# Gate and up of a feed-forward by seven block products for two batches, with the sums formed during attention

### Which function is being tuned?

```python
def _xattn(hidden_q, kv_c, ...):            # B=4 batches, S=512 rows, 16 heads, 64 keys per batch
    scores = einsum('bhsr,bhlr->bhsl', q_r, k_r)
    attn = softmax(scores, axis=-1)
    ...
    return ctx_lat.reshape(b, s, H * K) @ Wo.T

def _ffn(x, wq_gate, s_gate, wq_up, s_up, wq_down, s_down):   # DIM=512, HID=1408, int weights 0..63
    def _qlinear(x, wq, scale):
        W = (wq.astype(float32) - 128.0) * scale[:, None]
        return einsum('bsd,hd->bsh', x, W)
    gate = silu(_qlinear(x, wq_gate, s_gate))
    up = _qlinear(x, wq_up, s_up)
    return _qlinear(gate * up, wq_down, s_down)

x = x + tanh(g_xattn[0]) * _xattn(_layernorm(x), ctx, ...)
x = x + tanh(g_ffn[0]) * _ffn(_layernorm(x), ...)
```

### What does the change do?

Two batches are taken as the two halves of the columns, and the inner dimension of 512 as two halves, so that gate and up are a 2x2 block product made with seven products (Strassen's form by Winograd). The sums of weights s1, s2, s4 and one in place of a quarter of up's weights are formed by VectorE during attention; the sums of rows t1 to t4 are formed for each pair of tiles, split, and transposed by DMA with the plain quarters. After each block the seven products are added up on VectorE, ScalarE and GpSimd, each product in one PSUM bank of its own. The last tile's attention output stands ahead of the feed-forward, and the loading of the weight pieces is spread over periods 4 to 13. The loops over batches are unrolled into two pairs.

```diff
-PIECES_OF_PERIOD = {4 * m + m0 + k: (6 * m + 2 * k, 6 * m + 2 * k + 1)
-                    for m, m0 in ((0, 5), (1, 5), (2, 4)) for k in range(3)}
+PIECES_OF_PERIOD = {4: (0,), 5: (1, 2), 6: (3, 4), 7: (5, 6), 8: (7, 8), 9: (9, 10), 10: (11,),
+                    11: (12, 13), 12: (14, 15), 13: (16, 17)}
+DUOS = B // 2
+DUO = 2 * TPB
+HALF = D // 2
+QUARTER_W = 2 * HID
+OPERANDS = ("b22", "b11", "b21", "t1", "t2", "t3", "t4")
+ROWS_W = len(OPERANDS) * HALF
+OWN_W = 3 * HALF
+SUMS = ("s1", "s2", "s4")
...
-LAST_ATTENTION_AT = 1
...
+        def sum_block(name, c, j):
+            return sum_span(SUMS.index(name), c * HID + j * P)[0][:, 0:P]
...
+            def transpose_duo_rows(n, s):
+                sp.wait_ge((x2_hi_ready, x2_lo_ready)[s], 2 * n + 2)
+                if n < TPB:
+                    sp.wait_ge(attn_ready, DUO)
+                else:
+                    sp.wait_ge(p4_filled, n // TPB * JCH)
+                i = n % TPB
+                sp.dma_start_transpose(operand_blocks[:, 0:2 * len(OPERANDS), s, i * P:(i + 1) * P],
+                                       x2_rows[:, s * ROWS_W:(s + 1) * ROWS_W]).then_inc(x2_loaded[s], 16)
...
+            def second_part_of_duo_rows(n):
+                for k, (a, b, rows) in enumerate(((0, OWN_W, xn_both[:, HALF:]), (OWN_W, ROWS_W, x2_sums[:, :]))):
+                    pool.wait_ge(x2_hi_ready, 2 * n + k + 1)
+                    if n and k == 0:
+                        pool.wait_ge(x2_loaded[1], 16 * n)
+                    nc.gpsimd.tensor_tensor(lo_rows(a, b), rows, hi_rows(a, b), ALU.subtract).then_inc(x2_lo_ready, 1)
...
+            def second_parts_of_hidden(n):
+                for d in range(2):
+                    pool.wait_ge(h_hi_ready[d], n + 1)
+                    nc.gpsimd.tensor_tensor(h_part(d, 1, n % JCH), hid_sb[d][n % 2], h_part(d, 0, n % JCH),
+                                            ALU.subtract).then_inc(h_lo_ready[d], 1)
+            def duo(p):
+                for j in range(JCH):
+                    n = p * JCH + j
+                    if j:
+                        second_parts_of_hidden(n - 1)
+                    pool.wait_ge(u2_ready, n + 1)
+                    pool.wait_ge(p5_copied_again, n + 1)
+                    nc.gpsimd.tensor_tensor(gate2_sb, gate2_sb, u2_sb, ALU.add).then_inc(gate2_begun, 1)
+                    pool.wait_ge(u3_ready, n + 1)
+                    nc.gpsimd.tensor_tensor(hid_sb[1][n % 2], hid_sb[1][n % 2], u3_sb, ALU.add).then_inc(up2_ready, 1)
+                    if p == 0 and 2 <= j < 4 + NEWTONS:
+                        normalisation(X1, DUO, DUO, [j - 2])
+                    if p == 0 and j == JCH - 2:
+                        second_part_of_duo_rows(TPB)
+                second_parts_of_hidden(p * JCH + JCH - 1)
...
+            def duo_rows(n):
+                p, i = n // TPB, n % TPB
+                if i == 0:
+                    act.wait_ge(ln_ready, B + 1 + p)
+                if n == 0:
+                    act.wait_ge(x_lo_ready, NT)
+                else:
+                    act.wait_ge(x2_lo_ready, 2 * n)
+                    act.wait_ge(t_ready, n)
+                for k in range(2):
+                    normalise(xn[k], p * DUO + (1 - k) * TPB + i).then_inc(x2_norm_ready, 1)
+                if n:
+                    act.wait_ge(x2_loaded[0], 16 * n)
+                act.wait_ge(x2_norm_ready, 2 * n + 2)
+                nc.scalar.activation(hi_rows(0, OWN_W), xn_both[:, HALF:], ACT.Copy).then_inc(x2_hi_ready, 1)
+            def first_part_of_duo_sums(n):
+                act.wait_ge(t_ready, n + 1)
+                nc.scalar.activation(hi_rows(OWN_W, ROWS_W), x2_sums[:, :], ACT.Copy).then_inc(x2_hi_ready, 1)
...
+            def first_parts_of_hidden(n):
+                for d in range(2):
+                    act.wait_ge(hidden_ready[d], n + 1)
+                    nc.scalar.activation(h_part(d, 0, n % JCH), hid_sb[d][n % 2], ACT.Copy).then_inc(h_hi_ready[d], 1)
+            def duo(p):
                 for j in range(JCH):
-                    act.wait_ge(gate_filled, b * JCH + j + 1)
-                    nc.scalar.activation(sil[j % 2], gate_ps(j), ACT.Silu, scale=sg[:, j:j + 1]) \
-                        .then_inc(silu_ready, 1)
-                    act.wait_ge(hidden_ready, b * JCH + j + 1)
-                    nc.scalar.activation(h_part(0, j), hid[j % 2], ACT.Copy).then_inc(h_hi_ready, 1)
-                    if j in (1, 3) and not last:
-                        if j == 1:
-                            act.wait_ge(ln_ready, 5 if isinstance(b, int) and b == 0 else 6)
-                        i = j // 2
-                        rows(b * TPB + NT + TPB + i, b * TPB + TPB + i, i % 2)
-                if not last:
-                    for i in (2, 3):
-                        rows(b * TPB + NT + TPB + i, b * TPB + TPB + i, i % 2)
-            batch(0, False)
-            with act.Fori(1, B - 1) as b:
-                batch(b, False)
-            batch(B - 1, True)
+                    n = p * JCH + j
+                    act.wait_ge(p1_filled, n + 1)
+                    if n:
+                        act.wait_ge(gate1_ready, n)
+                    nc.scalar.activation(p1_sb, p1_ps, ACT.Copy).then_inc(p1_copied, 1)
+                    if j:
+                        first_parts_of_hidden(n - 1)
+                    act.wait_ge(p5_filled, n + 1)
+                    if n >= 2:
+                        act.wait_ge(h_lo_ready[1], n - 1)
+                    nc.scalar.activation(hid_sb[1][n % 2], p5_ps, ACT.Copy).then_inc(p5_copied, 1)
+                    act.wait_ge(p2_filled, n + 1)
+                    nc.scalar.activation(gate2_sb, p5_ps, ACT.Copy).then_inc(p5_copied_again, 1)
+                    if n == 0:
+                        act.wait_ge(ffn_scales_ready, 1)
+                    act.wait_ge(gate1_ready, n + 1)
+                    nc.scalar.activation(gate1_sb, gate1_sb, ACT.Silu, scale=sg[:, j:j + 1]).then_inc(silu_ready[0], 1)
+                    act.wait_ge(gate2_ready, n + 1)
+                    nc.scalar.activation(gate2_sb, gate2_sb, ACT.Silu, scale=sg[:, j:j + 1]).then_inc(silu_ready[1], 1)
+                    if p == 0 and j == JCH - 3:
+                        duo_rows(TPB)
+                    if p == 0 and j == JCH - 2:
+                        first_part_of_duo_sums(TPB)
+                first_parts_of_hidden(p * JCH + JCH - 1)
+            act.wait_ge(p_lo_ready, NT)
+            duo(0)
...
+            def sums_of_duo_rows(n):
+                dve.wait_ge(x2_norm_ready, 2 * n + 2)
+                if n:
+                    dve.wait_ge(x2_hi_ready, 2 * n)
+                    dve.wait_ge(x2_lo_ready, 2 * n)
+                nc.vector.tensor_tensor(row_of("t1"), b12_row, row_of("b11"), ALU.subtract).then_inc(t_step, 1)
+                nc.vector.tensor_tensor(row_of("t3"), row_of("b22"), b12_row, ALU.subtract).then_inc(t_step, 1)
+                dve.wait_ge(t_step, 3 * n + 2)
+                nc.vector.tensor_tensor(row_of("t2"), row_of("t3"), row_of("b11"), ALU.add).then_inc(t_step, 1)
+                dve.wait_ge(t_step, 3 * n + 3)
+                nc.vector.tensor_tensor(row_of("t4"), row_of("b21"), row_of("t2"), ALU.subtract).then_inc(t_ready, 1)
+            summed = [0]
+            def sum_of_weights(dst, one, other, op):
+                a = 0
+                while a < QUARTER_W:
+                    spans = [at_a(a) for at_a in (dst, one, other)]
+                    width = min([QUARTER_W - a] + [room for _, room in spans])
+                    out, in0, in1 = (span[:, 0:width] for span, _ in spans)
+                    nc.vector.tensor_tensor(out, in0, in1, op).then_inc(sums_step, 1)
+                    summed[0] += 1
+                    a += width
+                dve.wait_ge(sums_step, summed[0])
...
             statistics_of_period = {0: (4, 5, 6, 7), 4: (8, 9, 10, 11), 5: (12,), 6: (13,), 7: (14, 15)}
             for i in range(NT):
                 if i == NT - 1:
                     weight_maxima()
+                    residual(i - LAG - 1)
                 attention_scores(i)
-                if i == NT - 1:
-                    weight_flag()
-                if i > LAG:
+                if LAG < i < NT - 1:
                     residual(i - LAG - 1)
                 attention_sums(i)
                 if i == 0:
@@ -1010,10 +1247,23 @@
                     x_statistics(t)
                 for n in PIECES_OF_PERIOD.get(i, ()):
                     maximum_of_piece(n)
+                if i == NT - 1:
+                    weight_flag()
+                if i >= NT - TPB:
+                    sums_of_duo_rows(i - (NT - TPB))
+                if i == 10:
+                    dve.wait_ge(piece_cast, 2 * PPW)
+                    sum_of_weights(s1_of, a21, a22, ALU.add)
+                elif i == 11:
+                    sum_of_weights(s2_of, s1_of, a11, ALU.subtract)
+                elif i == 14:
```

(161 more changed lines are left out.)

306 lines of the change are left out of this document (195 added, 111 removed).

### Where does the old version spend its time?

How to read it: one execution, slowest core, us unless ns; L and a number is a source line. 1 busy time by engine, 2 the same in 40 slices (tenths; PEclk the granted TensorE clock), 3 DMA queues, 4 the chain that set the end, 5 groups by cost and what they waited for, 6 DMA issues and landing times.

```text
span 487.3 us, 6169 instructions
## 1 busy us (share of the span) xinstructions
PE 476.2 (98%) x2290; PEld 232.3 (48%) x2290; DVE 277.4 (57%) x398; ACT 212.7 (44%) x264; POOL 124.8 (26%) x175
## 2 busy tenths in 40 slices
PE   8979999989999999999999999999999999999997
PEld 5724388434444444444444444444444444444444
DVE  1666898773898867887874443243423443344433
ACT  2676967524447345456423433054411634024310
POOL 0000004167776566466530402000010101000000
PEclk9999999999999999999999999999999999999999
DMA  8994033854639749765550005100051002400001
GB/s 273 421 370 193 0 89 107 286 82 86 118 81 213 175 84 212 172 155 131 97 100 1 0 1 108 66 0 1 14 117 43 0 0 43 108 22 1 0 22 66
DMA packets 77610, 49.44 MB, mean 101 GB/s; under 512 B 69265, under 2 KB 69777, under 8 KB 76177
## 3 DMA queue, kind: packets, MB, share of 16 engines
q1 hardware_dynamic: 77296, 48.95, 37.5%
q10 hardware_dynamic: 288, 0.16, 0.1%
HBM read 28.13 MB, written 4.19 MB: 66 GB/s over the span
## 4 chain that ended last, share of the span: by engine, by line
PE 85%; ACT 6%; DMA 5%; issue 1%; SPq 1%; DVE 1%; POOL 0%; ACTq 0%; DVEq 0%
PE psum L1272 31%; PE psum L1244 17%; PE psum L1290 16%; PE psum L1229 15%; PE psum L1191 4%; DMA v_region<-in_wo 3%; ACT g_region L616 2%; PE psum L1141 1%; DMA work<-x_parts 1%; ACT v_region L638 1%; ACT g_region L676 1%; PE psum L1221 1%; PE psum L1117 1%; DVE v_region L830 1%; ACT work L660 0%
## 5 line engine op out<-in xcount | busy, mean ns | idle before, releaser
L1272 PE MATMUL psum<-x_parts,g_region 128*128 128x512 f16 x704 | 152.8, 379 | 0.0
L1272 PEld LDWEIGHTS psum<-x_parts,g_region 128*128 128x128 f16 x704 | 68.9, 98 | 83.2 <-issue 0.5
L533 POOL TENSOR_TENSOR x_parts<-work,x_parts 128x512 f16<-128x512 f32 x32 | 37.5, 1173 | 186.4 <-ACT x_parts L671 186.4
L1244 PE MATMUL psum<-v_region,work 128*128 (+1 forms) x384 | 85.2, 379 | 0.1
L1229 PE MATMUL psum<-g_region,work 128*128 (+1 forms) x360 | 80.0, 379 | 1.5 <-DMA work<-x_parts 1.5
L1290 PE MATMUL psum<-g_region 128*128 128x512 f16 (+1 forms) x374 | 76.7, 367 | 0.0
L1052 DVE SCALAR_TENSOR_TENSOR work<-psum,su,work 128x512 f32<-128x512 f32 x44 | 33.0, 750 | 60.4 <-PE psum L1272 58.4
L735 ACT ACTIVATE g_region<-work 128x512 f16<-128x512 f32 x44 | 27.7, 629 | 74.7 <-DVE work L1052 74.7
L1244 PEld LDWEIGHTS psum<-v_region,work 128*128 128x128 f16 x384 | 37.6, 98 | 45.5 <-issue 0.6
L732 ACT ACTIVATE work<-psum,sg 128x512 f32<-128x512 f32 x44 | 30.1, 685 | 60.2 <-PE psum L1272 60.2
L1229 PEld LDWEIGHTS psum<-g_region,work 128*128 128x128 f16 x360 | 35.1, 98 | 44.3 <-DMA work<-x_parts 2.0
(11 more groups left out here) (110 smaller groups left out, 404.9 us busy)
## 6 DMA issues: line engine op xcount, KB each, us to landing
work<-in_wffn SPq DMA_DIRECT2D x15, 512.0 KB, 4.0
x_res<-in_wq SPq DMA_DIRECT2D x4, 1024.0 KB, 17.0
out<-spare SPq DMA_DIRECT2D x15, 256.0 KB, 2.0
g_region<-in_wkcq SPq DMA_DIRECT2D x4, 768.0 KB, 15.0
v_region<-in_wo SPq DMA_DIRECT2D x3, 1024.0 KB, 13.7
x_res<-in_x SPq DMA_DIRECT2D x3, 1024.0 KB, 5.4
g_region<-in_wqr SPq DMA_DIRECT2D x4, 384.0 KB, 13.9
g_region<-in_wkckv SPq DMA_DIRECT2D x1, 1024.0 KB, 6.8
```

Source lines behind the costliest of these rows:

```text
L533: nc.gpsimd.tensor_tensor(x_rows[m][:, D:2 * D], xn[m], x_rows[m][:, 0:D], ALU.subtract) \
L1244: last = nc.tensor.matmul(out_ps(k), pt[:, m, sx, q, :], v_at(q, sy, b), start=q == 0 and sx + sy == 0, stop=q == PAIRS - 1 and sx == 1)
L1272: done = nc.tensor.matmul(ps, columns(w, m, c * HID + j * P, P), x2t[:, sx, c, :], start=c == 0 and (sx, w) == parts[0], stop=c == DCH - 1 ...
```

### How long did it take before?

| | us |
|---|---|
| median of 3 runs | 489.44 (488.84 to 490.75) |
| profiled execution, its own time | 489.18 |
| span of its trace | 487.3 |
| TensorE (PE) busy | 476.2 (98%) |
| VectorE (DVE) busy | 277.4 (57%) |
| ScalarE (ACT) busy | 212.7 (44%) |
| GpSimd (POOL) busy | 124.8 (26%) |
| TensorE in the chain that ended last | 85% of the span |

### Faster or slower?

Slower: a run takes 3.6% more time than it did.

The changed kernel takes 507.25 us (median of four runs, 507.06 to 507.97) against 490.09 us for the kernel before in the same comparison. The ratio is 1.0356, with a 95% interval of 1.0329 to 1.0383: slower by 17 us, where 481.5 us had been predicted. The spans of the two traces are 506.0 and 487.3 us, 18.7 us apart.

A forecast was written before the change was run, and what follows sets the result against it. TensorE's pace was taken as the feed-forward's time, with the added work's ring slightly longer per block. 489.4 - 18.8 (matmuls) + 7 (ring) + 4 (end of attention and turn) = 481.6 us; predicted 481.5 us, between 473 and 490.

The forecast's parts named there:

- The gain on TensorE: Gate and up: 616 matmuls in place of 704, so 88 x 0.213 = 18.8 us come off the path.
- I take 3 to 4 us for this: End of attention: VectorE falls behind and TensorE may wait for the last tile's softmax, transposes and fourth sum; 3 to 4 us.
- The turn between the pairs: Feed-forward, between the two pairs of batches: costs about 1 us.
- The length of a sum: VectorE during attention: four weight sums of 2816 columns, about 3.6 us each, called a bound.
- The ring: Feed-forward: closed path from one block's gate 2 to the next's; period 6.3 us instead of TensorE's 5.97.
- The give-back: Gate and up: the longer block period gives back 22 x 0.33 = 7 us of the gain.
- The way named for a slower result: Feed-forward: VectorE's traffic slows GpSimd, a block takes 6.9 us, attention's end adds 4: 495 us; slower at all: 0.14.

### Why was the prediction wrong?

The prediction had the kernel 8 us faster; it is 17 us slower. The main cause is that gate and up start 21.9 us late, since the work added ahead of them stands in the way of the last tiles of attention in the in-order queues of VectorE and SyncE; 3 to 4 us had been put down for it. (2.2 of the 21.9 us come from a fall of the clock and a longer wait at 32 us, among instructions that the change leaves alone.) The second is that the feed-forward became 3.2 us shorter, for which 12 us (18.8 less 7) had been put down.

**The gain on TensorE was right.** 88 matmuls fewer at one per 0.213 us, 18.8 us, was the claim; the chip takes 0.216 us each, so 19.0 us.

**"I take 3 to 4 us for this", the end of attention, is the step that failed.** The work was counted as columns at VectorE's rate (four weight sums of about 3.6 us) and set against its free time over a whole stretch. What counted was the order of the queues in one period. VectorE does its work in order, and the third sum stood in front of the weight maxima, a residual that TensorE's next tile waits for, and tile 15's softmax; that softmax began at 249.53 us, where it had begun at 235.28 us. SyncE's queue does its work in order too: the transposes stood behind the exchange of the maxima, which waited for VectorE, and tile 14's probabilities, split by 242.4 us, were issued for transposing 18 us later. With the third sum alone placed later, nothing removed, the kernel took 500.65 us instead of 507.25. With that, with the transposes ahead of the exchange, tile 12's residual ahead of the flag (the word in which VectorE writes, after the exchange, whether a weight is too large, and which TensorE reads) and tiles 14 and 15 ahead of TensorE's wait for the flag, it took 495.91 us, with gate and up 10.9 us earlier. With all sums left out, the products fed with plain weights and the old order kept it took 498.06 us, so the sums' work is not the whole of it. About 8 us of lateness remained after the four moves. The trace puts 4.6 us of waits in it down to the transposes; no run took those away, so that part is not shown. The turn between the pairs had been put at about 1 us, inside the same 4 us of the sum; around the first pair's down products alone TensorE waits 5.40 and 0.88 us.

**The length of a sum was the wrong kind of number.** About 3.6 us was called a bound, by the rate of 512 columns in 0.69 us (by which it is 3.8). It is no bound. The three instructions of that sum take 1.73 us when GpSimd is idle, and 7.05 us beside GpSimd, twice the bound. These are GpSimd's operations in the changed kernel during the 7.05 us, from 240.35 us on:

```profile
240.10 2.31 POOL L651 TENSOR_TENSOR spare<-work,spare 128x1024 f16<-128x1024 f32 x1 [1.21 <-ACT spare L836]
242.38 2.08 POOL L668 TENSOR_TENSOR x_rows<-work,x_rows 128x768 f16<-128x768 f32 x1
244.42 2.56 POOL L668 TENSOR_TENSOR x_rows<-x_sums,x_rows 128x1024 f16<-128x1024 f32 x1
```

and these are the durations (ns, least, median, largest) of the sum's instructions in this stretch, then in the kernel that has them placed later and the transposes ahead of the exchange:

```profile
L1206 DVE TENSOR_TENSOR g_region<-g_region x3: 2118/2469/2616, 240.3 to 244.9; 128x1024 f16<-128x1024 f16 x2, 128x768 f16<-128x768 f16 x1
```

```profile
L1206 DVE TENSOR_TENSOR g_region<-g_region x3: 554/660/685, 261.0 to 262.1; 128x1024 f16<-128x1024 f16 x2, 128x768 f16<-128x768 f16 x1
```

Beside GpSimd each instruction of VectorE takes about as long as GpSimd's. Placing the sum later doesn't by itself free it of this: in the kernel with that edit alone it again met GpSimd, at 255.33 us, and took 5.10 us; but there no tile of attention waited behind it. The Trainium skill, "SBUF — State Buffer", section "SBUF: two separate sides", says that a VectorE instruction with two inputs in SBUF and a GpSimd instruction that reads SBUF share a pair of ports under an exclusive lock: the first to start holds it for the whole instruction and the other fully blocks. The trace agrees, with 2.1 to 2.6 us for what takes 0.55 to 0.69 us alone.

**The ring was found, but by the wrong path and without its end.** The ring is the closed path of work from one block's gate 2 addition over several engines to the next block's. Its pace was put at 6.3 us a block; it is 6.43 us. The prediction led it through all of VectorE's products and ScalarE's two copies of product 5, to a GpSimd addition of 1.0 us. The trace shows it behind GpSimd's queue: after the cast of the first batch's hidden rows come two subtractions of 1.16 us and the addition of 1.27 us, in order. The give-back was put at 22 x 0.33 = 7 us; from the difference between 19.0 us and the measured 3.2 it was 15.8 us. The ring's share is shown: with GpSimd's addition and one copy replaced by one VectorE addition from PSUM, the block went at 6.04 us and the kernel took 497.14 us, 10.1 us less. TensorE pays for the lag only in its waits: those fell from 9.9 to 3.9 us, and with the wait at the second turn went its fall of the clock, 1.6 us. That the pace of 6.3 us came so near the measured one is in part luck, as the path behind it was another. The rows of the second pair's first tile, made inside the first block loop, hold the first turn by about 3 us more; moved behind it they gained 3.0 us net (504.23 us), with a new wait of 3.0 us in front of the second pair.

**The way named for a slower result was near but not it.** It had GpSimd slowed by VectorE's traffic in the ring, for 495 us. GpSimd's addition took 1.27 us there, hardly more than the subtraction's 1.17. It was VectorE that was held up by GpSimd, above all in attention.

**The clock was left out.** It was at full level everywhere in the trace of the kernel before, so no row of before could show its fall. In the changed kernel each of the large holes in TensorE's work from the end of attention on was followed by matmuls at the lower level: tile 13's 24 in 6.85 us instead of 5.34, tiles 14 and 15 in 12.19 us where 10.5 is the full pace, the first 11 of down in 4.85 and 4.15 us instead of 2.54. These four make 7.1 us. The Trainium skill, "TensorE: Matmul & The Clock Gate", section "What's actually happening", says that throttled is the default state and activity releases it; the rows agree, with the lower level behind waits of 2.13, 5.40, 6.03 and 9.93 us. A wait's length alone does not decide it: at 32 us the kernel before waited 3.30 us and went on at full level, while the kernel without GpSimd's addition to gate 2 waited 3.25 us there and its next 24 matmuls took 7.07 us instead of 5.37.

The two groups of moves, 11.3 us at the start and 10.1 us in the ring, touch different stretches. Together they would give about 486 us if they add up, a little under the 490 us of before; that kernel was not run.

### What carries over to other kernels?

When a change takes work from the bounding engine and gives it to engines that looked half idle, write down each in-order queue for the last period before the stages meet, and ask what stands in front of the instruction that the next stage waits for: here moves in order were worth 11 us, as much as leaving out all the added sums (9 us). Where several engines pass a tile around once per block, the pace is the longest closed path through all their queues, also through operations that only happen to stand in front; compare that with the bounding engine's time for a block before counting any gain. VectorE instructions with two SBUF inputs that meet GpSimd are priced by GpSimd's operation, so keep them apart or read one input from PSUM.

### What did the runs show of the hardware?

- A fp16 VectorE addition of 1024 columns from SBUF takes 0.66 to 0.69 us, as long as a float32 one of 512 columns (0.69 us, with one input in PSUM). The Trainium skill, "VectorE: DVE Perf Modes", section "Rules for kernel authors", gives a dense bf16 tensor_tensor from SBUF to SBUF a factor of two; the fp16 case here agrees.
- The wait for GpSimd also hits tiny instructions. The product of two 11-column rows on VectorE took 0.17 us in the changed kernel and 2.10 us in the kernel with the sum placed later, where it met a GpSimd operation of 2.31 us.
- It works both ways: GpSimd's addition of 512 columns took 1.27 us, and about 1.71 us in the 15 of 22 blocks in which VectorE's subtraction from SBUF, added by one experiment, had started just ahead of it.
- In the changed kernel's feed-forward two products of VectorE, 0.75 us each elsewhere, met GpSimd's subtractions of the inserted rows. On VectorE and on GpSimd:

```profile
345.49 1.96 DVE L1305 SCALAR_TENSOR_TENSOR work<-work,su 128x512 f32<-128x512 f32 x1
...
347.37 2.60 DVE L1309 SCALAR_TENSOR_TENSOR work<-work,su 128x512 f32<-128x512 f32 x1
```

```profile
345.25 1.65 POOL L668 TENSOR_TENSOR x_rows<-work,x_rows 128x768 f16<-128x768 f32 x1
346.85 2.58 POOL L668 TENSOR_TENSOR x_rows<-x_sums,x_rows 128x1024 f16<-128x1024 f32 x1
```

In the kernel before, the product had one of its inputs in PSUM and took 0.75 us in all 44 blocks (749 to 752 ns). An addition with one input in PSUM is not held up beside GpSimd either; this one ran beside GpSimd's subtraction of 332.08 us in the changed kernel and took what it always takes:

```profile
332.52 0.68 DVE L1321 TENSOR_TENSOR work<-work,psum 128x512 f32<-128x512 f32 x1
```
